# Spread maxima, output projection of the first half inside the attention, and projections as three float32r products each

## The diff under test

- The projections q, k, g and v: weights and inputs are split into a high and a low float32r part, and each float32 product becomes three float32r products (high-high, low-high, high-low). The low part of the input is a subtraction on VectorE.
- `a`, `o` and the state work on 64 rows or 65 columns for one head, without the zeros beside it; the decay of the state is multiplied on GpSimd.
- The maxima of three units (`WIDE`) lie in the feed-forward stage, with one reduction over 1024 columns each; those of units 3 to 7 are spread evenly over the steps of units 0 to 6.
- The units go by halves of the queries first; after unit 3, the output projection of the first half lies between the steps of units 4 to 6.
- Keys and queries go to memory and back by halves ("stack", h).
- The buffers of the first two units' queries share memory with the queries and values of the first attention.

```diff
-        o.extend([("pv", h), ("bo", h)])
-    o.append(("stack",))
+        o.extend([("pv", h), ("bo", h), ("stack", h)])
...
+    def spread(units):
+
+        keys = []
+        for u in units:
+            keys.extend(maxima(u))
+            if u - 1 in units:
+                keys.insert(len(keys) - GR * TT + 2, ("mt", u - 1))
+        return keys + [("mt", units[-1])]
...
-    merge(ff[start:middle], maxima(0))
-    o.extend(ff[middle:middle + 2] + [("mt", 0)])
-    merge(ff[middle + 2:], maxima(1))
-
+    merge(ff[start:], spread(range(WIDE)))
+
+    first_half = {(KV, 3): [("at", 0, 0)], (KV + 1, 0): [("at", 0, 1)], (KV + 1, 2): [("wo", 0)]}
+    first_half.update({(KV + 2 + n // 3, 0 if n == 3 else 2 * n - 2): [("wo", n), ("nb", 3, n - 1)] for n in range(1, TT)})
...
-        end = main.index(("s", u, TT - 1, 2))
-        o.extend(main[at:at + 3] + [("mt", u + 1)])
-        merge(main[at + 3:end], maxima(u + 2) if u + 2 < NU else [])
-        at = end
...
+    end = main.index(("s", NU - 1, 0, 0)) - 8
+    merge(main[:end], spread(range(WIDE, NU)))
...
+            elif k == "mx" and key[1] < WIDE:
+                subs = [(key, [4 + w % 4, 5 + w % 4])]
+                w += 2
...
+                        v.tensor_tensor(x0T_low[:, kd, :], src, x0T[:, kd, :].bitcast(F32), ALU.subtract).then_inc(S["x0_low"], 1)
...
+                            g.tensor_tensor(faded[:, pp, :, :], state[:, c % 2, 2 * pp:2 * pp + 2, :],
+                                            c_pow[:, 2 * pp:2 * pp + 2].unsqueeze(2).to_broadcast([P, 2, 2 * WIN]),
+                                            ALU.mult).then_inc(S["faded"], 1)
...
+                            last = v.tensor_reduce(neg[:, u % 2, n:n + 1], ps47[:, lo:lo + 2, :].rearrange("p a n -> p (a n)"),
+                                                   AX.X, ALU.max, negate=True).then_inc(S["mx"], 1)
...
+            def three(pairs):
+
+                return [term for (a, a_low), (c, c_low) in pairs for term in ((a, c), (a_low, c), (a, c_low))]
...
-                        product(bank[plan[key][0][0]], [(w[:, kd, p * P:(p + 1) * P], x0T[:, kd, :]) for kd in range(KD)])\
+                        j = 0 if k == "q" else 1
+                        ps_ = slice(p * P, (p + 1) * P)
+                        product(bank[plan[key][0][0]],
+                                three([((w_in[:, j, kd, ps_], w_in_low[:, j, kd, ps_]), (x0T[:, kd, :], x0T_low[:, kd, :])) for kd in range(KD)]))\
                             .then_inc(fills(key), 1)
...
+                        for j in range(2):
+                            for e in range(2):
+                                rows, p = slice(64 * e, 64 * e + 64), 2 * pp + j
+                                last = product(bank[4 + e][:, j * P:(j + 1) * P], [(KT[rows, p, cs], Qf[rows, p, cs])])
...
-                            terms = [(Am[:, p, e * P:(e + 1) * P], Vz[:, c, p, e * WIN:(e + 2) * WIN]) for e in range(2)]
...
+                            for e in range(2):
+                                last = mm(o[:, (2 * j + e) * WIN:(2 * j + e + 1) * WIN], Am[:, p, e * P:(e + 1) * P], Vz[:, c, p, e * WIN:(e + 1) * WIN],
+                                          start=(e == 0 and not carried), stop=True, skip_group_check=True)
```

More of the change, by code:

```diff
@@ L28 @@
 SLOTS = 6
+WIDE = 3
 MX_START = 10
@@ L145, in sequence_order @@
                     main.append(("av", *last, h // 2))
[L146 to L151, removed]
-        end = main.index(("s", u, TT - 1, 2))
-        o.extend(main[at:at + 3] + [("mt", u + 1)])
-        merge(main[at + 3:end], maxima(u + 2) if u + 2 < NU else [])
-        at = end
-    o.extend(main[at:] + [("av", NU - 1, TT - 1, 0), ("av", NU - 1, TT - 1, 1), ("ot", NU - 1), ("tr", NU - 1)])
-    o.extend(("at", h, k) for h in range(2) for k in range(KD))
-    for t in range(NT):
+                if u:
+                    main.extend({(0, 3): [("ot", u - 1)], (1, 1): [("tr", u - 1)]}.get((c, h), []))
+                if h == 0:
+                    main.extend(first_half.get((u, c), []))
+    end = main.index(("s", NU - 1, 0, 0)) - 8
+    merge(main[:end], spread(range(WIDE, NU)))
+    o.extend(main[end:] + [("av", NU - 1, TT - 1, 0), ("av", NU - 1, TT - 1, 1), ("ot", NU - 1), ("tr", NU - 1)])
+    o.extend(("at", 1, k) for k in range(KD))
+    for t in range(TT, NT):
         o.append(("wo", t))
-        if 0 < t < NT - 1:
+        if t < NT - 1:
             o.append(("nb", 3, t - 1))
+    for first, second in (("mt", "ml"), ("tr", "dv")):
+        for u in range(NU):
+            i = at = o.index((first, u)) + 1
+            taken = 0
+            while i < len(o) and i < at + 4:
+                taken += {"mx": 2, "mt": 1, "tr": 1, "at": 1, "wo": 1}.get(o[i][0], 0)
+                if taken > 2 or o[i] == ("at", 1, 0):
+                    break
+                i += 1
+            o.insert(i, (second, u))
     return o
@@ L234, in plan_banks @@
             if k == "a":
-                subs = [(key[:3] + (2 * key[3] + j,), [4 + j]) for j in range(2)]
+                subs = [(key + (e,), [4 + e]) for e in range(2)]
             elif k == "u":
-                subs = [(key[:3] + (2 * key[3] + j,), [(n + j) % 4]) for j in range(2)]
-                n += 2
+                subs = [(key, [n % 4])]
+                n += 1
             elif k == "o":
                 subs = [(key, [6 + key[3]])]
+            elif k == "mx" and key[1] < WIDE:
+                subs = [(key, [4 + w % 4, 5 + w % 4])]
+                w += 2
+            elif k == "mt" and key[1] < WIDE:
+                subs = [(key, [4 + w % 4])]
+                w += 2
             elif k == "mx":
@@ L407, in program @@
         state = sb("state", [P, 2, NP0, 2 * WIN])
-        q_own = sb("q_own", [P, 4, GR, HALF], F32R)
-        q_buf = [q_own[:, i] for i in range(4)] + [r4_view(f"q_late{i}", [P, GR, HALF], 2048 * i)[:] for i in range(2)]
+        faded = sb("faded", [P, 2, 2, 2 * WIN])
+        q_own = sb("q_own", [P, 2, GR, HALF], F32R)
+        q_buf = [r2_view("q_first", [P, GR, HALF])[:], r3_view("q_second", [P, GR, HALF])[:], q_own[:, 0], q_own[:, 1]]
+        q_buf += [r4_view(f"q_late{i}", [P, GR, HALF], 2048 * i)[:] for i in range(2)]
         k_stack = sb("k_stack", [P, KV, HALF], F32R)
@@ L419, in program @@
         ln_s = sb("ln_s", [P, 2, 16])
-        ps = [ctx.enter_context(nc.psum_tensor(f"bank{b}", [P, HALF], F32)) for b in range(4, 8)]
+        ps47 = ctx.enter_context(nc.psum_tensor("bank", [P, 4, HALF], F32))
         ps03 = ctx.enter_context(nc.psum_tensor("banks", [P, 4, HALF], F32))
         plan = plans["loop"]
-        bank = [ps03[:, i, :] for i in range(4)] + [t[:, :] for t in ps]
+        bank = [t[:, i, :] for t in (ps03, ps47) for i in range(4)]
         order_of = {}
@@ L516, in _ @@
             for j, n in enumerate(("wq", "wk", "wv", "wg")):
-                load(w_in[:, j], A[n].rearrange("(k p) n -> p k n", p=P))
+                load(w_raw[:, j], A[n].rearrange("(k p) n -> p k n", p=P))
             load(w_out[:], A["wo"].rearrange("(k p) n -> p k n", p=P))
@@ L559, in turn @@
                     if key[0] == "stack":
[L561 to L572, removed]
+                        h = key[1]
+                        cut = slice(h * HALF, (h + 1) * HALF)
+                        sp.wait_ge(S["parts"], at(b, "parts", 3 * (h + 1)))
+                        sp.dma_start(k_dram[:, :, cut].rearrange("i p n -> p i n"), k_parts[:, :, cut].bitcast(F32)).then_inc(S["k_out"], 16)
+                        for i in range(2):
+                            sp.dma_start(q_dram[i, :, cut].rearrange("(m p) n -> p m n", p=P), q_parts[:, i, :, cut].bitcast(F32)).then_inc(S["q_out"], 16)
+                        sp.wait_ge(S["k_out"], at(b, "k_out", 16 * (h + 1)))
+                        for i, part in enumerate((0, 0, 1)):
+                            row = 64 * h + HD * i
+                            sp.dma_start(k_stack[row:row + HD, :, :].bitcast(F32),
+                                         k_dram[part, :, cut].rearrange("(k d) n -> d k n", d=HD)).then_inc(S["ks"], 16)
+                        if h == 0:
+                            sp.wait_ge(S["q_out"], at(b, "q_out", 32))
+                            for u in range(4):
+                                fill_queries(b, u)
                     elif key == ("s", 0, 0, 0):
@@ L706, in relu @@
                     h, f = i // NF, i % NF
+                    if i == NF and b.part == "loop":
+                        act.wait_ge(S["q_out"], at(b, "q_out", 64))
                     act.wait_ge(S["fz"], at(b, "fz", i + 1))
@@ L911, in turn @@
                         else:
[L912 to L915, removed]
-                            v.scalar_tensor_tensor(Qbd[64:128, p, 1, :], src[64:128], 0.0, t_exp[64:128, i % 2, :],
-                                                   ALU.max, ALU.add).then_inc(S["phi"], 1)
-                            dve.wait_ge(S["phi"], at(b, "phi", i + 1))
```

(89 more changed lines are left out.)

153 lines of the change are left out of this document (80 added, 73 removed).

## The computation

```python
# block 1: linear attention with decay, 8 heads of 64
q = phi(x @ W_Q.T); k = phi(x @ W_K.T); v = x @ W_V.T      # phi(u) = elu(u) + 1
S = g * S + outer(k_t, v_t); z = g * z + k_t               # a scan over the tokens
y_t = (S^T q_t) / (z . q_t + 1e-6)
out = (y * sigmoid(x @ W_g_w.T + W_g_b)) @ W_O.T
# block 2: sigmoid(xr @ W_r) * (square(relu(xk @ W_k)) @ W_v), xr and xk mixed with the token before
# block 3: softmax attention, 16 query heads of 16 over 4 key heads, then @ Wo + bo
# block 4: hidden = x @ W1 + b1 (1024 wide)
#          relu(hidden + c * sin(theta + 0.1 * hidden)) @ W2 + b2
x = layernorm(x + block(x))                                # four times
```

## The kernel as it stood

| what | value |
|---|---|
| median of 3 runs | 7705.88 us (7702.33 to 7710.66) |
| profiled execution, time | 7707.89 us |
| profiled execution, span | 7706.2 us, mean granted clock 0.94 |
| TensorE matmuls busy | 6764.0 us (88%) |
| TensorE weight loads busy | 3444.7 us (45%) |
| VectorE busy | 5199.9 us (67%) |
| ScalarE busy | 3680.9 us (48%) |
| GpSimd busy | 1174.4 us (15%) |
| reductions of the maxima, 4096 | 2632.2 us, 685 ns each |

### Its profile

The page is one execution under the profiler, slowest core; times in us unless marked ns, Lnnn a source line. Parts: engine busy times, 40 slices in busy tenths (PEclk is TensorE's granted clock), DMA queues, the critical chain, the costliest instruction groups (busy, mean ns, idle before and its releaser), DMA issues.

```text
span 7706.2 us, 118054 instructions
## 1 busy us (share of the span) xinstructions
PE 6764.0 (88%) x33024; PEld 3444.7 (45%) x33024; DVE 5199.9 (67%) x11161; ACT 3680.9 (48%) x4999; POOL 1174.4 (15%) x1680
## 2 busy tenths in 40 slices
PE   7699898988989889898898988989889898898988
PEld 5245263452634536354363543535335363452633
DVE  5656667666675766856668566685766767666674
ACT  3353634536345363543645446354454544536345
POOL 1012021120211202012020120201202021120211
PEclk9799998998989999999999989999899999999989
DMA  1302102020120201102011030110301103011030
GB/s 41 52 7 38 21 24 41 7 48 11 26 38 7 49 16 31 28 7 49 16 35 24 7 53 12 35 24 7 57 8 35 24 7 57 7 38 21 14 50 7
DMA packets 141832, 207.99 MB, mean 27 GB/s; under 512 B 30192, under 2 KB 74224, under 8 KB 141168
## 3 DMA queue, kind: packets, MB, share of 16 engines
q1 hardware_dynamic: 141168, 199.78, 14.4%
HBM read 136.76 MB, written 58.72 MB: 25 GB/s over the span
## 4 chain that ended last, share of the span: by engine, by line
PE 49%; issue 24%; DVE 13%; POOL 7%; ACT 5%; DMA 1%; DVEq 1%; SPq 0%; POOLq 0%; ACTq 0%
PE banks L1100 13%; PE bank L1286 11%; PE bank L1257 10%; DVE neg L1019 8%; PE bank L1100 6%; PE banks L1318 4%; PE banks L1274 3%; POOL r L674 3%; ACT r L793 3%; PE banks L1107 2%; POOL ln_s L658 1%; POOL xs L663 1%; POOL xf L668 1%; PE bank L1107 1%; POOL ln_s L656 1%
## 5 line engine op out<-in xcount | busy, mean ns | idle before, releaser
L1019 DVE TENSOR_REDUCE neg<-bank 128x1 f32<-128x512 f32 x4096 | 2632.2, 685 | 560.3 <-PE bank L1257 516.5
L793 ACT ACTIVATE r<-banks 128x1024 f32<-128x1024 f32 x2048 | 2008.6, 1022 | 1368.2 <-PE banks L1274 1363.0
L1257 PE MATMUL bank<-k_stack,q_own 48*128 48x512 f32 x3072 | 848.0, 548 | 466.3 <-DVE neg L1019 313.9
L1286 PE MATMUL bank<-r,v_aug 128*32 128x512 f32 x8192 | 1202.7, 663 | 12.0 <-ACT r L793 10.0
L1257 PEld LDWEIGHTS bank<-k_stack,q_own 48*128 48x128 f32 x3072 | 317.4, 202 | 1406.8 <-DVE neg L1019 1146.0
L656 POOL TENSOR_TENSOR ln_s<-ln_s,cols 128x1 f32<-128x1 f32 x512 | 129.4, 253 | 4394.7 <-DVE ln_s L891 4394.7
L1274 PE MATMUL banks<-q_own,k_stack 50*128 50x512 f32 x3072 | 679.4, 470 | 46.1 <-ACT r L793 33.2
L1305 PE MATMUL banks<-r_a,w_f 128*128 128x512 f32 x1024 | 538.4, 646 | 73.3 <-DVE r L1063 72.9
L1100 PE MATMUL bank<-r 128*128 128x130 f32 (+1 forms) x3072 | 570.1, 312 | 13.0 <-DVE r L940 12.2
L1318 PE MATMUL banks<-w_f,r 128*128 128x256 f32 x2048 | 531.2, 396 | 29.7 <-DVE r L1063 19.7
L1100 PE MATMUL banks<-r_b,w_in 128*128 128x512 f32 x1024 | 497.5, 631 | 16.5 <-ACT r_b L720 10.1
(11 more groups left out here) (145 smaller groups left out, 8572.9 us busy)
## 6 DMA issues: line engine op xcount, KB each, us to landing
q_own<-q_scratch SPq DMA_DIRECT2D x576, 128.0 KB, 9.0
q_scratch<-q_parts SPq DMA_DIRECT2D x16, 2048.0 KB, 10.4
q_late<-q_scratch SPq DMA_DIRECT2D x192, 128.0 KB, 6.4
xs<-x SPq DMA_DIRECT2D x64, 256.0 KB, 3.5
out<-xf SPq DMA_DIRECT2D x32, 512.0 KB, 3.0
k_stack<-k_scratch SPq DMA_DIRECT2D x96, 128.0 KB, 7.0
k_scratch<-k_parts SPq DMA_DIRECT2D x16, 512.0 KB, 4.9
q_own<-m_parts SPq DMA_DIRECT2D x384, 8.0 KB, 1.9
```

The source lines that it names most:

```text
L793: a(probs[:, 4 * (c % 2) + h, :], ps03[:, lo:lo + 2, :].rearrange("p a n -> p (a n)"), ACT.Exp, scale=1.0 / HD ** 0.5).then_inc(S["p"], 1)
L1019: v.tensor_reduce(neg2[:, n, r:r + 1], src, AX.X, ALU.max, negate=True).then_inc(S["mx"], 1)
L1257: mm(bank[plan[key + (r,)][0][0]], q_buf[slot][rows, h, t * P:(t + 1) * P], k_stack[rows, u // 2, :], start=True, stop=True).then_inc(fill ...
L1286: last = mm(bank[7][32 * h:32 * h + 32, :], v_aug[:, TT * r + c, u // 2, :], probs[:, 4 * (c % 2) + h, r * HALF:(r + 1) * HALF], start=(c ...
```

## Expected

TensorE was taken to bound the kernel where the change acts. Terms of -12 - 7 + 8 - 21 - 6 = -38 us per sequence, 610 over 16, gave 7100 us, range 6880 to 7340.

## Measured

Change in run time: -2.3%.

The changed kernel takes 7526.0 us (median of 4 runs, 7515.6 to 7535.9) against 7704.1 us before (4 runs): a ratio of 0.977, 95% interval 0.9753 to 0.9787. The profiled execution has a span of 7534.0 us. The forecast was 7100 us with a range from 6880 to 7340; the time lies 186 us above that range.

A forecast was written before the change was run, and what follows sets the result against it.

The forecast's parts named there:

- the predicted 38: Whole kernel, per sequence: the sum of all terms, 38 us less, 610 us over 16 sequences.
- the third unit of maxima: Feed-forward stage: three wide maxima units for two narrow ones add 14 us of VectorE, about 8 us showing.
- the tail: End of each sequence: it loses half of its projection and normalization, 6 us less.
- the transfers by halves: Queries written by halves: most of TensorE's 8.9 us wait for them goes, 7 us less per sequence.
- Softmax attention: Second attention: five maxima units over seven units, shorter waits; 181 against 202 us, 21 us less.
- Projections: Six float32r products each, 1.44 against 1.84 us; 32 of them give 12 to 13 us per sequence.
- the prediction of no gain: Recurrence: fewer columns don't shorten its matmuls, about 0.16 us each beside weight loads of 190 ns; gain nothing.
- The way it could have ended slower: 128-row float32r product at 0.5 us, projection 3.0 us, spread maxima only moving waits: about 8000 us; slower 0.06.

## Looking back

### Why the prediction was wrong

The outcome first. The kernel became 178 us faster (2.3%) because the softmax attention lost 21.8 us of 196.1 and the first attention with its surroundings 10.6 us of 182.7 in every turn; it became no faster than that because the feed-forward stage grew from 95.6 to 118.7 us. Of this growth, 18.4 us are one hole, made by the order of the transfers. With the order alone mended the kernel took 7251.6 us, inside the range of the prediction, which was 6880 to 7340 around 7100. Even so a turn is then 26.7 us shorter and not the predicted 38: the third unit of maxima cost more and the tail gave less than was put for them.

**The step that failed: the transfers by halves.** The prediction took it that writing queries and keys by halves would remove 7 us of TensorE's 8.9 us wait for queries. That wait did go, from 8.6 to 1.7 us per stage (means of 14, with the order mended). But the prediction counted the wait that the change removes and put the one that it adds at nothing. One queue issues all these transfers in order. The new order puts 24 fills of the queries (3 MB) ahead of the small write of the second half's keys, and ScalarE may not start the feed-forward stage before that write has ended, since it reuses its memory. The write was issued 10 us late and took 13.8 us; ScalarE waited 21.2 us, and TensorE was busy for 3.25 of 20 us there. Both facts could be read in the code: the wait for `k_out` (the keys' write) in ScalarE's first step, which rose from 16 to 32, one write to two, and the fills, which stood under the first half. The move of the fills behind the keys, and nothing else, gave back 274 us. The Trainium skill, page "DMA: Bandwidth & Descriptors", section "Queues, rings and completion order", says that each DMA engine consumes the descriptors of a ring in order; the trace agrees, with 13.8 us for a 256 KB write behind the fills, where with the fills behind it ScalarE started 4.3 us after its issue.

**The third unit of maxima: its cost was put too small.** The prediction had 14 us more of VectorE's time in the feed-forward stage (three wide units for two narrow ones), 8 of them visible, and with the 7 us gained on the transfers the stage 1 us longer. With the transfers mended the stage is 100.3 us, 4.7 more than before, although the wait for the queries is 6.9 us shorter: 11.6 us came on top of that, where 8 were put. Going back from three to two units made the stage 85.3 us, 15.0 less. The prediction counted VectorE's time alone. The unit also has 32 matmuls: TensorE was busy 88.6 us of the stage with three units and 77.6 with two, VectorE 83.7 and 66.1, and TensorE's waits for the wide reductions were only 0.8 us. Which of the two engines sets the 15.0 us was not tested. With two units the stage is 10.3 us shorter than before, by halves and wide reductions together. So the measured +23.1 us is -10.3, +15.0 for the third unit and +18.4 for the hole.

**Softmax attention: the difference was right, for more reasons than were named, and in part by luck.** Predicted were 21 us less, from 202 to 181; measured are 21.8 less, from 196.1 to 174.3, as the prediction worked from one of the two longest turns of the kernel before (an attention of 204.7 us) and both its figures are too high by 6 to 7 us. It gave shorter waits and one unit less as the reasons; it didn't name the granted clock, though it quoted 0.82. With only the spreading put into the kernel before, still with six units, the attention fell from 196.1 to 180.7 us, the mean granted clock in it rose from 0.915 to 0.959, and the kernel took 7422.1 us: 276 us less, more than the whole change brought. That is the main source of the gain. With the spreading undone in the changed kernel (with the transfers mended and five units either way), the attention rose from 174.0 to 212.7 us, the clock fell from 0.964 to 0.825, and the kernel took 7891.3 us. The Trainium skill, page "TensorE: Matmul & The Clock Gate", section "What's actually happening", says that the default state is throttled and that activity releases it; the trace agrees in direction, in that with the same reductions and scores TensorE was idle 30.3 of 212.7 us at the lower clock and 17.5 of 174.0 at the higher. In the kernel before the idle shares lie closer (29.1 of 196.1 us, and spread 24.3 of 180.7), and why the spread order keeps the clock up there was not tested.

Not all of the attention's change helped. Six units spread take 180.7 us in the kernel before and 195.5 in the changed one (with its transfers mended), so the order of the units, the output projection moved in and the later steps for `m_parts` and the division cost about 15 us there. The trace with six units shows waits for the banks that these two steps hold (3.4 and 4.2 us in 160). Which of the three parts brings how much stays open; the sixth unit's removal gave 21.5 us and covered it.

**Projections: as predicted in their own stretches.** A projection in three float32r products each was predicted at 1.44 us against 1.84. A float32 one takes 1.71 us (3.43 us for two), and the float32r products follow each other by 0.233 us, 1.40 us for the six of one projection. Putting the float32 products back lengthened the rest of a turn by only 4.9 us, since the wait told in the next paragraph went with them. From the first projection to the first step of the recurrence the two halves took 26.5 and 27.0 us against 32.3 and 32.4, together 11.2 us less; predicted were 12 to 13. The recurrence of the first half took 27.7 against 28.2 us: the prediction of no gain held.

**Tail: mis-sized, the gain was eaten at the head of the next turn.** Predicted were 6 us less. From the last `av` to the first projection the kernel before takes 16.4 us and the changed one 17.0 (means of 15). With the projections in float32 the same stretch is 12.5 us, 3.9 less than before, so the moved output projection does shorten it. The changed kernel needs the low part of x, and it is VectorE's first instruction of the new turn:

```profile
1873.13 0.18 DVE L934 BATCH_NORM_AGGREGATE ln_s<-ln_s 128x2 f32<-128x6 f32 x1
1873.16 0.06 DVE L933 MEMSET ln_s<- 128x1 f32 x1
1876.87 1.29 DVE L943 TENSOR_TENSOR x_low_part<-banks,x_high 128x512 fp32r<-128x512 f32 x2 [3.55 <-issue]
```

VectorE starts it 3.55 us after its last instruction of the old turn, without any wait named, and TensorE waits 5.26 us where it waited 0.82. For this reason undoing the float32r products cost only 103 us.

**The way it could have ended slower** was a 128-row float32r product of 0.5 us together with a spread that gives nothing; the product took 0.233 us. Its 8000 us did not follow from its terms: 37 us more for the projections, 7 less, 8 more and 6 less are 32 us per sequence, or about 8200 us.

### What to carry to other kernels

When a transfer is cut in halves, list what the issuing queue now holds ahead of the small transfer that someone waits for, and who waits to reuse its source; a wait whose count grows from one half to two is the place to look. Where TensorE's granted clock is under 1 in a stage, first spread the work that makes it wait evenly over the whole stage: here that alone took 276 us off the kernel before, where the whole change took 178. A filler is free only while every engine that it uses has time: a further unit of maxima kept TensorE busy 11.0 us longer and VectorE 17.6, and lengthened the stage by 15.0.

### What the hardware showed that was not expected

- A float32r matmul of 128 rows and 512 columns follows the one before by 0.23 us at a granted clock of 1.00, with 188 ns of weight load hidden beside it; a float32 matmul is two instructions of 0.43 us. In the first 2.7 us of a turn, after TensorE had waited 5.26 us for VectorE, the granted clock is 0.50 and the float32r one takes 0.43 us. Two lines of after, at a clock of 1.00:

```profile
1883.72 0.40 PE L1146 MATMUL banks<-w_in_low,x_high 128*128 128x512 f32 x1
1883.95 0.40 PE L1146 MATMUL banks<-w_in_high,x_high 128*128 128x512 f32 x1
```

- At the seam of the loop VectorE stands still for 3.4 to 3.9 us in every turn, with no wait. Before it did so too, for 4.2 to 4.9 us, where nothing on the path needed it:

```profile
1943.98 1.21 DVE L1076 TENSOR_SCALAR xf<-ln_x,ln_s 128x256 f32<-128x256 f32 x2 [4.64 <-issue]
```

The Trainium skill, page "Runtime: NRT & Kernel Launch", section "Instruction fetch mechanics", says that a taken branch to a page outside the engine's instruction memory costs a fetch before it goes on. That would fit; no run here isolates it.

- Two heads on 64 rows each instead of one padded pair on 128 rows save little: the eight short matmuls of an `a` step take 0.64 us from start to the next group and the four long ones before took 0.86, while the update after them went from 0.45 to 0.56 us.
